# Rows of slots instead of turned columns: gates transposed in the gather, and a scatter without transposes

## The diff under test

The product with an expert's `wo_e` now has slots on the partitions: four products of 96 rows by 256 columns instead of two of 128 rows by 384 columns. ScalarE copies them to `out_e`, and 8 DMAs an expert put 12 rows of slots each on the partitions `e * 12` and up of `slot_out`, where the 96 slots of a pair are the partitions and its features lie along the columns. For that the slots of a group of 96 now belong to the pairs `n`, `n + 4`, `n + 8`, ... The gated 0/1 matrices are made in four parts and transposed in the gather (`turn_gates`, three groups behind), in the place of the eight filling products after it. The scatter multiplies the two directly, two pairs to a bank, over eight banks; ScalarE has no work in it, and its loops are unrolled.

```diff
+        chosen_gate = sb("chosen_gate", PAIRS * E * PS)
...
+        g_gate, g_slot, g_left = sem("g_gate"), sem("g_slot"), sem("g_left")
+        spare = (p_rows, p_cols)
...
-            for q in range(NQ):
-                gather(q)
-
-            keep_clock_up(nc, consts, p_rows, 8)
+            def turn_gates(q):
+
+                pe.wait_ge(g_gate, q // (NQ // PARTS) + 1)
+                wait(pe, g_left, q - 1)
+                for n in range(QUAD):
+                    last = nc.tensor.transpose(spare[q % 2][0:E * PS, n * TOK:(n + 1) * TOK],
+                                               chosen_gate[0:TOK, q * QC + n * E * PS:q * QC + (n + 1) * E * PS],
+                                               ident[0:TOK, 0:TOK])
+                last.then_inc(g_slot, 1)
+
+            BEHIND = 3
+            for q in range(NQ + BEHIND):
+                if q < NQ:
+                    gather(q)
+                if q >= BEHIND:
+                    turn_gates(q - BEHIND)
...
         def by_expert(dst, base, q, dtype=None):
 
-            return view(dst, 0, P, q * (QUAD * PS) + base, [[PS, QUAD], [NS, E], [1, PS]], dtype)
+            return view(dst, 0, P, q * PS + base, [[GS, QUAD], [NS, E], [1, PS]], dtype)
...
-            with act.Fori(0, NQ // 2) as i:
-                for j in range(2):
-                    q = i * 2 + j
+            act.wait_ge(r_cols, 1)
+            for q in range(NQ + 3):
+                if q < NQ:
                     act.wait_ge(g_mm, q + 1)
                     for c in range(DC):
                         nc.scalar.copy(by_expert(slot_parts[0], c * E * NS, q),
-                                       by_pair(banks[j][c])).then_inc(g_act, 1)
+                                       by_pair(banks[q % 2][c])).then_inc(g_act, 1)
+                if q >= 3:
+                    r = q - 3
+                    act.wait_ge(g_slot, r + 1)
+                    nc.scalar.copy(gate_slots[0:E * PS, r * QUAD * TOK:(r + 1) * QUAD * TOK],
+                                   spare[r % 2][0:E * PS, 0:QUAD * TOK]).then_inc(g_left, 1)
...
-            pool.wait_ge(r_chosen, PARTS)
-            nc.gpsimd.tensor_tensor(view(chosen_gate, 0, TOK, 0, [[PS, PAIRS * E], [1, PS]]),
-                                    view(chosen, 0, TOK, 0, [[PS, PAIRS * E], [1, PS]]),
-                                    view(gates, 0, TOK, 0, [[1, PAIRS * E], [0, PS]]), ALU.mult)
+            n = PAIRS * E // PARTS
+            for part in range(PARTS):
+                pool.wait_ge(r_chosen, part + 1)
+                nc.gpsimd.tensor_tensor(view(chosen_gate, 0, TOK, part * n * PS, [[PS, n], [1, PS]]),
+                                        view(chosen, 0, TOK, part * n * PS, [[PS, n], [1, PS]]),
+                                        view(gates, 0, TOK, part * n, [[1, n], [0, PS]]), ALU.mult
+                                        ).then_inc(g_gate, 1)
             expert_weights_low(nc, pool, expert_weights, 0)
...
+        out_e = [sb(f"out_e{j}", NG * D, GS) for j in range(2)]
+        spread = [sem(f"spread{j}") for j in range(2)]
...
+            def spread_rows(e):
+
+                wait(sp, a_o, DC * (e + 1))
+                for q in range(NQ):
+                    sp.dma_start(slot_out[e * PS:(e + 1) * PS, q * QUAD * D:(q + 1) * QUAD * D],
+                                 out_e[e % 2][q * PS:(q + 1) * PS, :]).then_inc(spread[e % 2], 16)
+
             for e in range(2, E):
                 wait(sp, weights.low_made, e - 1)
                 load_expert_qkv(sp, io, weights, e)
                 wait(sp, m_o, e - 3)
                 load_expert_out(sp, io, weights, e)
+                if e >= 4:
+                    spread_rows(e - 4)
+            for e in range(E - 4, E):
+                spread_rows(e)
+            for j in range(2):
+                sp.wait_ge(spread[j], 16 * NQ * E // 2)
...
-                for c in range(DC):
-                    last = nc.tensor.matmul(p_o[:, c * 512:c * 512 + NS], wo_e[u % 4][:, c * P:(c + 1) * P],
-                                            avT[:], start=True, stop=True)
+                for g in range(NG):
+                    last = nc.tensor.matmul(p_o[0:GS, g * D:(g + 1) * D], avT[:, g * GS:(g + 1) * GS],
+                                            wo_e[u % 4][:], start=True, stop=True)
                 last.then_inc(m_o, 1)
...
-        def leave(copy, u, c):
-
-            return copy(view(slot_out, 0, P, (c * E + u) * PS, [[DC * E * PS, PAIRS], [1, PS]]),
-                        view(p_o, 0, P, c * 512, [[PS, PAIRS], [1, PS]]))
...
+                    wait(act, spread[t % 2], 16 * NQ * ((t - 2) // 2))
                     for c in range(DC):
-                        leave(nc.scalar.copy, t - 2, c).then_inc(a_o, 1)
+                        nc.scalar.copy(out_e[t % 2][:, c * 512:(c + 1) * 512], p_o[0:GS, c * 512:(c + 1) * 512]
+                                       ).then_inc(a_o, 1)
...
-def build_scatter(nc, io, consts, h_all, slot_out, chosen_gate):
+def build_scatter(nc, io, consts, h_all, slot_out, gate_slots):
...
+        BANKS = 8
+        final = [ctx.enter_context(nc.sbuf_tensor(f"final{j}", [TOK, QUAD * D], F32)) for j in range(2)]
+        p_f = [ctx.enter_context(nc.psum_tensor(f"p_f{j}", [P, 512], F32)) for j in range(BANKS)]
         c_out = [sem(f"c_out{j}") for j in range(2)]
...
+        c_mm, c_fin = sem("c_mm"), sem("c_fin")
+        TWOS = PAIRS // 2
         block = ctx.enter_context(nc.Block())
 
         @block.sync
         def _(sp):
...
+            for q in range(NQ):
+                wait(sp, c_fin, (q + 1) * 2)
+                sp.dma_start(io["out"][q * QUAD:(q + 1) * QUAD].rearrange("q t n -> t q n"),
+                             final[q % 2][:].rearrange("t (q n) -> t q n", q=QUAD)).then_inc(c_out[q % 2], 16)
             for j in range(2):
                 sp.wait_ge(c_out[j], 16 * NQ // 2)
 
...
         @block.tensor
         def _(pe):
...
+            for k in range(TWOS):
+                wait(pe, c_fin, k - BANKS + 1)
+                for j in range(2):
+                    u = 2 * k + j
+                    last = nc.tensor.matmul(p_f[k % BANKS][0:TOK, j * D:(j + 1) * D],
+                                            gate_slots[0:ES, u * TOK:(u + 1) * TOK],
+                                            slot_out[0:ES, u * D:(u + 1) * D], start=True, stop=True)
+                last.then_inc(c_mm, 1)
 
         @block.vector
         def _(dve):
...
+            for k in range(TWOS):
+                q = k // 2
+                wait(dve, c_mm, k + 1)
+                wait(dve, c_out[q % 2], 16 * (q // 2))
+                nc.vector.tensor_tensor(final[q % 2][:, k % 2 * 2 * D:(k % 2 + 1) * 2 * D],
+                                        p_f[k % BANKS][0:TOK, :], h_all[0:TOK, 2 * k * D:(2 * k + 2) * D], ALU.add
+                                        ).then_inc(c_fin, 1)
 
 
 def build(nc, io):
```

More of the change, by code:

```diff
@@ L768, in _, with build_routing @@
                     add_turned(g, i)
-def build_routing(nc, io, logits, xn2_all, consts, expert_weights, chosen_gate, slot_parts, slot_angles):
+def build_routing(nc, io, logits, xn2_all, consts, expert_weights, gate_slots, slot_parts, slot_angles):
     with ExitStack() as ctx:
@@ L1204, in _ @@
                                         ALU.add).then_inc(g_s, 1)
-def build_scatter(nc, io, consts, h_all, slot_out, chosen_gate):
+def build_scatter(nc, io, consts, h_all, slot_out, gate_slots):
     with ExitStack() as ctx:
-        def sb(name, cols, rows=P):
-            return ctx.enter_context(nc.sbuf_tensor(name, [rows, cols], F32))
         def sem(name):
@@ L1216, in build_scatter @@
         ES = E * PS
[L1217 to L1223, removed]
+        BANKS = 8
+        final = [ctx.enter_context(nc.sbuf_tensor(f"final{j}", [TOK, QUAD * D], F32)) for j in range(2)]
+        p_f = [ctx.enter_context(nc.psum_tensor(f"p_f{j}", [P, 512], F32)) for j in range(BANKS)]
         c_out = [sem(f"c_out{j}") for j in range(2)]
-        c_T, c_back, c_mm, c_fin = sem("c_T"), sem("c_back"), sem("c_mm"), sem("c_fin")
+        c_mm, c_fin = sem("c_mm"), sem("c_fin")
+        TWOS = PAIRS // 2
         block = ctx.enter_context(nc.Block())
@@ L1329, in build @@
         build_attention(nc, io, h_all, xn2_all, logits, consts)
-        chosen_gate = sb("chosen_gate", PAIRS * E * PS)
+        gate_slots = sb("gate_slots", PAIRS * TOK)
         slot_parts = [sb(f"slot_rows_{part}", DC * E * NS, F32R) for part in ("hi", "lo")]
@@ L1334, in build @@
         weights = ExpertWeights(nc, ctx)
-        build_routing(nc, io, logits, xn2_all, consts, weights, chosen_gate, slot_parts, slot_angles)
+        build_routing(nc, io, logits, xn2_all, consts, weights, gate_slots, slot_parts, slot_angles)
         slot_out = xn2_all
         build_experts(nc, io, consts, weights, slot_parts, slot_angles, slot_out)
-        build_scatter(nc, io, consts, h_all, slot_out, chosen_gate)
```

(1 more changed line is left out.)

## What the kernel has to compute

```python
k = min(max(T // SPARSITY, 2), T)                      # 49 // 8 = 6
logits = jax.nn.sigmoid(jnp.einsum('bth,eh->bte', X, Wr))
topk_vals, topk_I = jax.lax.top_k(logits.transpose(0, 2, 1), k)
Xg = jnp.take_along_axis(X, idx_flat[:, :, None], axis=1).reshape(B, E, k, H)
Q, K, V = jnp.split(jnp.einsum('beki,eij->bekj', Xg, Wqkv), 3, axis=-1)
...
AV = jnp.einsum('bekm,bemd->bekd', A, V)
AV = AV * topk_vals[..., None]
Xpre = jnp.einsum('bekj,eji->beki', AV, Wo)
out = out.at[jnp.arange(B)[:, None], idx_flat].add(Xpre.reshape(B, E * k, H))
...
h = h + _L0_ffn_ref(_layernorm(h, axis=-1), L0_ffn_Wr, L0_ffn_Wqkv, L0_ffn_Wo)
```

## Where the time went without the edit

| | before |
|---|---|
| median of 3 runs | 473.64 us (472.51 to 479.23) |
| the profiled execution | 473.99 us, span 472.2 us |
| busy over the span: TensorE, VectorE, ScalarE, GpSimd | 89%, 67%, 44%, 63% |
| first transpose of the scatter (L1267) | 440.72 us |
| issue of one DMA on SyncE, experts' stage | 0.33 to 0.47 us |
| weights' DMA `wo_e`, issue to landing, median | 2.6 us |
| one group of four pairs in the gather, steady | 2.43 us (first product of one at 354.95, of the next at 357.38) |
| VectorE, operation of 98x256 / 128x384 / 128x768 | 0.42 / 0.55 / 0.95 us |

### Its profile

The page is one execution under the profiler, slowest core; times in us unless marked ns, Lnnn a source line. Parts: engine busy times, 40 slices in busy tenths (PEclk is TensorE's granted clock), DMA queues, the critical chain, the costliest instruction groups (busy, mean ns, idle before and its releaser), DMA issues. The chain is left out here.

```text
span 472.2 us, 12498 instructions
## 1 busy us (share of the span) xinstructions
PE 421.4 (89%) x4750; PEld 360.2 (76%) x4750; DVE 314.5 (67%) x700; ACT 206.4 (44%) x537; POOL 296.2 (63%) x259
## 2 busy tenths in 40 slices
PE   4896789999999899999999988998699889997896
PEld 3786677888788788788788867676598879885674
DVE  3775376677477667676577577696576588893474
ACT  4335226436435635444534634643123355643453
POOL 7785179799979979979979948744150444521000
PEclk9998799999999999999999999999599999999799
DMA  7431000101101100111000000000200312200134
GB/s 237 162 104 28 26 27 28 53 20 29 35 27 28 52 29 28 36 44 28 27 28 1 3 2 1 3 3 0 90 0 1 93 46 76 58 1 0 35 112 126
DMA packets 13302, 20.40 MB, mean 43 GB/s; under 512 B 1152, under 2 KB 8768, under 8 KB 13248
## 3 DMA queue, kind: packets, MB, share of 16 engines
q1 hardware_dynamic: 13248, 19.64, 14.1%
HBM read 16.43 MB, written 3.21 MB: 42 GB/s over the span
## 5 line engine op out<-in xcount | busy, mean ns | idle before, releaser
L695 POOL TENSOR_SCALAR k_blocks<-k_turned,consts 128x784 f32<-128x784 f32 x28 | 63.2, 2261 | 0.0
L515 ACT COPY probsT<-p_pT 128x392 f32<-128x392 f32 x64 | 28.0, 488 | 50.4 <-PE p_pT L277 50.4
L726 POOL TENSOR_SCALAR xn<-h_all,moments,rstd 98x256 f32<-98x256 f32 x32 | 39.7, 1239 | 3.4
L764 POOL TENSOR_SCALAR xn_all<-h_all,moments,rstd 98x256 f32<-98x256 f32 x32 | 39.2, 1226 | 3.4
L761 POOL TENSOR_TENSOR rstd<-var_eps,minus_half 98x1 f32<-98x1 f32 x32 | 18.1, 566 | 36.5 <-DVE var_eps L662 36.4
L586 DVE TENSOR_TENSOR turn_cos<-p_s,consts 128x784 f32<-128x784 f32 x16 | 15.6, 974 | 34.7 <-PE p_s L302 34.7
L633 DVE TENSOR_REDUCE row_max<-p_s 128x16 f32<-128x784 f32 x32 | 31.1, 973 | 11.2 <-PE p_s L259 10.5
L689 POOL TENSOR_TENSOR patch_lo<-patches,patch_hi 128x588 fp32r<-128x588 f32 x22 | 32.0, 1456 | 8.8 <-ACT patch_hi L454 8.8
L337 PE MATMUL p_s<-w_tok_hi,patch_hi 128*98 128x256 f32 x192 | 31.2, 299 | 6.8 <-ACT w_tok_hi L479 6.8
L470 ACT COPY v_blocks<-p_s 49x128 f32<-49x128 f32 x128 | 33.2, 259 | 8.6 <-PE p_s L315 5.9
L522 ACT ACTIVATE probs<-scores 128x392 f32<-128x392 f32 x64 | 30.9, 531 | 11.1 <-DVE scores L638 11.1
(11 more groups left out here) (159 smaller groups left out, 1141.7 us busy)
## 6 DMA issues: line engine op xcount, KB each, us to landing
patches<-in_patchesT SPq DMA_DIRECT2D x27, 294.0 KB, 2.8
out_rows<-final SPq DMA_DIRECT2D x8, 392.0 KB
w_e<-in_L_ffn_Wqkv SPq DMA_DIRECT2D x8, 384.0 KB, 3.5
k_blocks<-in_patchesT SPq DMA_DIRECT2D x5, 294.0 KB, 7.4
wo_e<-in_L_ffn_Wo SPq DMA_DIRECT2D x8, 128.0 KB, 2.6
k_blocks<-in_L_tok_W SPq DMA_DIRECT2D x2, 384.0 KB, 4.5
k_blocks<-in_L_attn_w_qkv SPq DMA_DIRECT2D x1, 768.0 KB, 8.9
consts<-in_consts SPq DMA_DIRECT2D x1, 344.0 KB, 7.7
```

The costliest lines, as they stand in the source:

```text
L695: nc.gpsimd.tensor_scalar(view(k_blocks[g % 2], 0, P, j * T, [[GI * SC, 2], [SC, GI], [1, T]]), view(k_turned, 0, P, 0, [[GT, 2], [T, GI], ...
L726: nc.gpsimd.tensor_scalar(xn[u % 2][0:TOK, :], h_all[0:TOK, u * D:(u + 1) * D], moments[0:TOK, 0:1], rstd[0:TOK, 0:1], ALU.subtract, ALU.m ...
L764: nc.gpsimd.tensor_scalar(xn2_all[0:TOK, u * D:(u + 1) * D], h_all[0:TOK, u * D:(u + 1) * D], moments2[0:TOK, 0:1], rstd2[0:TOK, 0:1], ALU ...
```

## A guess before measuring

TensorE was taken to set the pace in gather and experts, and two output buffers in the changed scatter. Adding 6.3 us and keeping 4.3 of the scatter's saving gave 2.0 us more: 475 us, range 466 to 481.

## Measured

The kernel now needs 2.9% more time.

The changed kernel took 494.59 us (median of 4 runs, 485.54 to 498.71) against 473.76 us for the kernel before: ratio 1.0293, 95% interval 1.0175 to 1.041. Two of its four runs (498.29 and 498.71 us) are left out of that ratio as slow ones, though all four runs of the second series took about as long.

A forecast was written before the change was run, and what follows sets the result against it.

The forecast's parts named there:

- the term for the gather: Gather: four more transposes of about 0.1 us each, cadence 2.85 us instead of 2.43; 2.1 us, plus 0.6 for ScalarE's copies.
- The longer product: Experts: four matmuls of 256 columns for two of 384, 0.4 us more an expert, 3.4 us for eight.
- hidden behind the work for the first seven experts: Experts' stage: the spreads of experts 0 to 6 hide behind the work.
- The start of the scatter: After the last expert's copies: eight spreads issue and land, so the scatter starts near 445.3 us instead of 440.7.
- The scatter: First matmul to the end: bound by two output buffers, 22.6 us instead of 31.5; 4.3 us kept after the later start.
- the sum: Whole kernel: 6.3 us added less 4.3 kept is 2.0 us more, about 475 us with rounding.
- The way to the other side: Spreads landed by 442.5 us, scatter 10 us shorter, longer product hidden: about 466.5 us; faster by over 2% given 0.12.

## Afterwards

### Why the prediction was wrong

The forecast was 475 us, no difference to speak of; measured were 494.59 us against 473.76 us in a first series and 497.69 against 475.3 us in a second. Two runs of the changed kernel were profiled: its fastest, of 485.54 us, called the first profile here, and one of 498.1 us of the second series, called the second.

**The main cause.** The change splits GpSimd's product of the gates into four parts that begin while VectorE is still making `chosen`. With that split alone in the kernel before, the time rose from 475.46 to 490.61 us; with the split kept but begun only after all of `chosen` was made, the changed kernel took 483.98 us instead of 497.69. So the overlap of the two engines is the cause, not the number of parts. The way it acts, as the traces show it: VectorE's four operations take 6.19 us beside GpSimd instead of 3.57, TensorE waits 1.58 us for a bank, and behind that wait its granted clock falls from 2.4 to 1.2 GHz and stays there to the end of the gather, a stage in which TensorE sets the pace. The gather took 40.0 us instead of 21.9 in the second profile.

The Trainium skill, "SBUF — State Buffer", section "Who interferes with whom", says that a VectorE instruction with two inputs in SBUF contends with a GpSimd instruction that reads SBUF. By that rule, the trace agrees: `chosen` is made from two such inputs, and where the operations overlap, VectorE's are 2.6 us longer and GpSimd's four parts 2.1 us (7.96 us instead of 5.89).

The last link, from the stall to the clock, is argued from the order of events. Six profiles have the stall before the gather's third group, 1.58 us long in five of them and 2.37 us in one. In five the clock fell 1.4 to 2.2 us after TensorE had resumed, and in the sixth, the fastest run (485.54 us, granted clock 0.952 over the span), it stayed at 1.00 through the gather, which took 26.3 us. The two profiles without the stall have no fall there. Why that one run was spared is open, and no run took the stall away and left the overlap.

**The step that failed** is the term for the gather: four more transposes a group, a cadence of 2.85 us instead of 2.43, with the copies 2.7 us in all, at full clock. It counted the transposes and passed over the one line of the change that makes two engines read memory at once, and so put nothing down for the stall or for the clock. In the second profile the gather cost 18.1 us more than before, in the first 4.3. The term itself was well sized: with the split begun late, the gather takes 24.47 us, 2.5 more than before, and a group of four pairs 2.8 us.

**The longer product** with `wo_e` (four products of 256 columns instead of two of 384) was forecast at 3.4 us for eight experts. In the traces one takes 1.97 us instead of 1.56 to its end, 0.4 more: that step holds. But the stage of the experts grew by 7.4 us. The prediction had the spreads, the DMAs that put an expert's rows into `slot_out`, hidden behind the work for the first seven experts. They are not: leaving them out gave 2.5 us back, and in the second profile ScalarE waited three times, 4.5 us in all, for weights whose load SyncE issues behind the spreads, which it never did without them. What is left, some 1.5 us, fits the clock, which was at 0.50 for 6 to 7 us of the stage in both profiles and at 1.00 up to 435.5 us, 3.5 us before its end, in the kernel before. With the split alone, where the products are the old ones, the same stage was 2.1 us longer than before with 6.8 us at 0.50; no run changed that clock and nothing else.

**The start of the scatter** was forecast 4.6 us later, counted from the last expert's copies, and came 6.6 us later. The spread was taken for eight issues of 0.43 us and a landing of 2.6. An issue took 0.71 us, one began each 0.75 us, and the last landed 1.7 us after it; with all eight in one DMA the gap was still 7.13 us instead of 8.28, so the transfer of 393 KB by itself nearly fills it. Without spreads the kernel took 486.61 us, 11.1 less: they cost more than the scatter gives.

**The scatter** was forecast at 22.6 us from its first product and bound by its two output buffers. It took 23.07 and 22.80 us, and the chain of waits is store, addition, store: the bound was the right one. That the number comes so close is luck. A buffer came round each 4.4 us, not 4.9, as a store took 2.95 us, not 3.4; and the stage started with the clock at 0.50, which the sum did not have and which cost 1.8 us. With a start at full clock it took 21.0 us.

The way to the other side (spreads landed by 442.5 us, a scatter at TensorE's pace, the longer product hidden in waits) came about in none of its three parts. The sum itself is loose by tenths: 473.64 us and 2.0 make 475.6, not 475, and 439.0 us with eight issues of 0.43 and a landing of 2.6 makes 445.0, not 445.3; neither matters here.

The loss in the second profile adds up: 18.1 us in the gather, 7.4 in the experts, 6.6 ahead of the scatter and 0.7 ahead of the gather, less 8.7 in the scatter, is 24.1 us, the difference of the spans 496.3 and 472.2.

### What to carry to other kernels

Before starting an engine earlier, look at what the others read at that moment: an operation off the critical path that overlaps with one on it can cost more than the wait it removes. In a stage that TensorE fills, a wait of 1.6 us was followed by a loss of fifteen here, so read the granted clock and the number of records beside the busy share. A layout that a later stage likes has to be delivered by somebody; where the last delivery can't hide, set its whole transfer time against what the later stage saves, and look at what else queues behind the deliveries before it.

### What was not expected of the hardware

- Back at work, TensorE did not regain its clock: in the second profile it was busy 12.00 of 12 us from 354 to 366 and again from 366 to 378 us, and granted 0.53 and 0.50; the clock came back only among the experts, near 389 us. The Trainium skill, "TensorE: Matmul & The Clock Gate", section "What's actually happening", says that activity releases the throttle; here 24 us without a gap did not release it, and the measurement decides.
- In none of the five profiles with the fall did the clock come back while the gather's own products ran. With the split alone it came back near 380 us, in the eight filling products behind the gather, and with filling products put among the last transposes near 384 us, in the midst of them. What in these products did it is not shown.
- A DMA of 12 rows of 4 KB from SBUF to SBUF took SyncE 0.71 us to issue (median of 64); most loads of weights took 0.33 to 0.52 us.
- ScalarE's copy of 128x384 took 882 ns when it wrote single fp32 numbers 8 elements apart, and 482 ns in runs of 12.
